# Last stage of a transformer tower: the final layer norm taken four tiles back, its statistics split in two, its epsilon on GpSimd

**Trace summary.** One profiled execution on the slowest core, in us unless ns is written; L12 is line 12 of the kernel. 1 busy time (PEld: TensorE's weight loads), 2 busy tenths in 40 slices (PEclk: granted clock), 3 DMA queues, 4 the chain that ended last, 5 costly groups with the idle time before them and its releaser, 6 DMA issues. The chain is left out here.

```text
span 1482.2 us, 38071 instructions
## 1 busy us (share of the span) xinstructions
PE 1268.9 (86%) x13888; PEld 922.4 (62%) x13889; DVE 1009.9 (68%) x2057; ACT 790.8 (53%) x1518; POOL 490.7 (33%) x642
## 2 busy tenths in 40 slices
PE   5799999996866559999999999999841799999698
PEld 3577777774233337888788788888631444444476
DVE  4888888886876446777777777777659244444377
ACT  3355555553887534555555555555420466565365
POOL 2223333331626301221211212112114466666233
PEclk9899999997887788999999999999965799999799
DMA  7020200000000555333334343433327233334596
GB/s 307 2 87 2 87 2 2 2 2 2 0 1 1 152 118 142 94 94 98 94 104 113 98 118 98 121 94 94 98 95 298 69 135 131 134 127 133 174 249 182
DMA packets 176279, 146.55 MB, mean 99 GB/s; under 512 B 139904, under 2 KB 149248, under 8 KB 174976
## 3 DMA queue, kind: packets, MB, share of 16 engines
q1 hardware_dynamic: 165904, 115.15, 26.8%
q0 software_dynamic: 9216, 28.32, 5.6%
q10 hardware_dynamic: 1008, 0.98, 0.2%
HBM read 91.47 MB, written 52.95 MB: 97 GB/s over the span
## 5 line engine op out<-in xcount | busy, mean ns | idle before, releaser
L1224 POOL TENSOR_TENSOR normed<-probs,inv 128x512 f32<-128x512 f32 x64 | 66.7, 1043 | 431.8 <-DVE inv L1308 431.8
L1323 DVE TENSOR_TENSOR oT_lo<-ps_o,oT_hi 64x256 bf16<-64x256 f32 x256 | 107.9, 422 | 98.0 <-ACT oT_hi L1189 95.5
L85 PE MATMUL ps_p<-h1T_hi,wqkv_hi 128*128 128x256 bf16 x512 | 142.1, 278 | 7.9 <-DVE h1T_lo L1253 6.4
L86 PE MATMUL ps_p<-h1T_lo,wqkv_hi 128*128 128x256 bf16 x512 | 141.4, 276 | 0.0
L87 PE MATMUL ps_p<-h1T_hi,wqkv_lo 128*128 128x256 bf16 x512 | 141.3, 276 | 0.0
L1144 ACT COPY qkv<-ps_p 64x512 f32<-64x512 f32 x128 | 73.6, 576 | 89.2 <-PE ps_p L87 88.5
L1783 ACT COPY ps_eu<-bias_e 128x1024 f32 x72 | 73.1, 1017 | 89.7 <-DVE g L1820 81.3
L1859 PE MATMUL ps_eu<-we_hi,xT_hi 128*128 x288 | 110.8, 385 | 5.6 <-issue 2.8
L1189 ACT CAST oT_hi<-ps_o 64x256 bf16<-64x256 f32 x256 | 93.9, 367 | 39.7 <-PE ps_o L1447 37.5
L1859 PE MATMUL ps_eu<-we_lo,xT_hi 128*128 x288 | 110.2, 383 | 0.0
L1859 PE MATMUL ps_eu<-we_hi,xT_lo 128*128 x288 | 110.2, 383 | 0.0
(11 more groups left out here) (287 smaller groups left out, 3734.6 us busy)
## 6 DMA issues: line engine op xcount, KB each, us to landing
value_rows<-v_tok SPq DMA_DIRECT2D x128, 128.0 KB, 2.5
v_in<-value_rows SPq DMA_DIRECT2D x32, 512.0 KB, 4.1
pair_g<-gated_rows SPq DMA_DIRECT2D x32, 512.0 KB, 4.7
patches<-patches_in SPq DMA_DIRECT2D x3, 3072.0 KB, 10.6
ew_f<-we_in SPq DMA_DIRECT2D x16, 512.0 KB, 4.3
expert_weights<-ew_hi SPq DMA_DIRECT2D x17, 256.0 KB, 2.0
expert_weights<-ew_lo SPq DMA_DIRECT2D x17, 256.0 KB, 2.4
qkv<-fold_in SPq DMA_DIRECT2D x2, 2048.0 KB, 18.4
```

The costliest lines, as they stand in the source:

```text
L85: nc.tensor.matmul(out, sh, mh, start=first and k == 0, stop=False)
L86: nc.tensor.matmul(out, sh, ml, start=False, stop=False)
L1323: ins = nc.vector.tensor_tensor(lo[q, pp], src[64 * pp:64 * pp + 64, ip], hi[q, pp], ALU.subtract)
```

**Old kernel.**

| | us |
|---|---|
| median of three runs | 1481.16 |
| the profiled execution's own time | 1483.96 |
| its span | 1482.2 |
| TensorE busy, share of the span | 1268.9, 86% |
| VectorE busy, share | 1009.9, 68% |
| ScalarE busy, share | 790.8, 53% |
| GpSimd busy, share | 490.7, 33% |
| first load of the last stage starts in the chain of waits | 1387.32 |

**Reference program.**

```python
def _layernorm(x, axis=-1, eps=1e-05):
    m = jnp.mean(x, axis=axis, keepdims=True)
    v = jnp.var(x, axis=axis, keepdims=True)
    return (x - m) / jnp.sqrt(v + eps)

for e in range(E):
    h = jnp.einsum('btd,hd->bth', x, W1[e]) + b1[e]
    a, b = jnp.split(h, 2, axis=-1)
    g = a * jax.nn.sigmoid(b)
    eo = jnp.einsum('bth,dh->btd', g, Wo) + bo
    out = out + eo * comb[..., e:e + 1]
...
h = _layernorm(h + _L1_ffn_ref(h, ...), axis=-1)
```

**Change tried.** ScalarE normalises tile t-4 in step t, where it took t-3. VectorE's statistics are split: the first pass over tile t-2 stays at the end of step t, and the aggregation, now of tile t-3, stands between `mixed` and the lower half of tile t-1. Epsilon is added by GpSimd. `mv`, `rstd` and `shift` have four buffers each, where they had two; `final` keeps two. All steps of all engines are written out, where the middle ones ran in a loop.

```diff
+def one_by_one(step, n):
+    for t in range(n):
+        step(t, t % 4, t // 4)
...
-        mv = [sb(f"c_mv{u}", [P, 2]) for u in range(2)]
-        rstd = [sb(f"c_rstd{u}", [P, 1]) for u in range(2)]
-        shift = [sb(f"c_shift{u}", [P, 1]) for u in range(2)]
+        mv = [sb(f"c_mv{u}", [P, 2]) for u in range(4)]
+        rstd = [sb(f"c_rstd{u}", [P, 1]) for u in range(4)]
+        shift = [sb(f"c_shift{u}", [P, 1]) for u in range(4)]
...
-                in_fours(sp, step, N, OUT_BACK)
+                one_by_one(step, N + OUT_BACK)
...
-                    if on(t - 3, N):
-                        normalise(t - 3, (place - 3) % 4, 2 * four + place // 2 - (1 if place % 2 else 2))
+                    if on(t - 4, N):
+                        normalise(t - 4, place, 2 * four + place // 2 - 2)
...
             @block.vector
...
+                    if on(t - 3, N):
+                        statistics(t - 3, (place - 3) % 4)
                     if on(t - 1, N):
...
                     if on(t - 2, N):
-                        statistics(t - 2, (place - 2) % 4)
+                        first_statistics(t - 2, (place - 2) % 4)
+
+                def first_statistics(t, place):
+                    wait(dve, s["c_down"], t + 1)
+                    nc.vector.bn_stats(stats[place % 2][:, :], ps_y[place][:, :]).then_inc(s["c_var"], 1)
 
                 def statistics(t, place):
-                    u = place % 2
-                    wait(dve, s["c_down"], t + 1)
-                    nc.vector.bn_stats(stats[u][:, :], ps_y[place][:, :]).then_inc(s["c_var"], 1)
                     wait(dve, s["c_var"], 2 * t + 1)
-                    wait_apart(dve, s["c_final"], t - 1)
-                    nc.vector.bn_aggr(mv[u][:, :], stats[u][:, :]).then_inc(s["c_var"], 1)
-                    wait_apart(dve, s["c_var"], 2 * t + 2)
-                    nc.vector.tensor_scalar(rstd[u][:, :], mv[u][:, 1:2], EPS, None, ALU.add).then_inc(s["c_eps"], 1)
+                    wait_apart(dve, s["c_rstd"], 2 * t - 6)
+                    nc.vector.bn_aggr(mv[place][:, :], stats[place % 2][:, :]).then_inc(s["c_var"], 1)
...
             @block.gpsimd
...
-                    if on(t - 2, N):
-                        root(t - 2, u)
+                    if on(t - 3, N):
+                        root(t - 3, (place - 3) % 4)
...
+                def root(t, place):
+                    r, x = rstd[place], mv[place]
+                    wait(pool, s["c_final"], t - 3)
+                    wait_apart(pool, s["c_var"], 2 * t + 2)
+                    nc.gpsimd.tensor_scalar(r[:, :], x[:, 1:2], EPS, None, ALU.add).then_inc(s["c_eps"], 1)
                     wait_apart(pool, s["c_eps"], t + 1)
...
```

More of the change, by code:

```diff
@@ L1953, in normalise @@
                     wait(act, s[f"c_out{u}"], 16 * pair)
-                    nc.scalar.activation(final[u][:, :], ps_y[place][:, :], ACT.Identity, scale=rstd[u][:, 0:1], bias=shift[u][:, 0:1]
+                    nc.scalar.activation(final[u][:, :], ps_y[place][:, :], ACT.Identity, scale=rstd[place][:, 0:1],
+                                         bias=shift[place][:, 0:1]
                                          ).then_inc(s["c_final"], 1)
-                in_fours(act, step, N, 3)
+                one_by_one(step, N + 4)
             @block.vector
@@ L1974, in step @@
                     if on(t - 2, N):
-                        statistics(t - 2, (place - 2) % 4)
+                        first_statistics(t - 2, (place - 2) % 4)
+                def first_statistics(t, place):
+                    wait(dve, s["c_down"], t + 1)
+                    nc.vector.bn_stats(stats[place % 2][:, :], ps_y[place][:, :]).then_inc(s["c_var"], 1)
                 def statistics(t, place):
-                    u = place % 2
-                    wait(dve, s["c_down"], t + 1)
-                    nc.vector.bn_stats(stats[u][:, :], ps_y[place][:, :]).then_inc(s["c_var"], 1)
                     wait(dve, s["c_var"], 2 * t + 1)
-                    wait_apart(dve, s["c_final"], t - 1)
-                    nc.vector.bn_aggr(mv[u][:, :], stats[u][:, :]).then_inc(s["c_var"], 1)
-                    wait_apart(dve, s["c_var"], 2 * t + 2)
-                    nc.vector.tensor_scalar(rstd[u][:, :], mv[u][:, 1:2], EPS, None, ALU.add).then_inc(s["c_eps"], 1)
-                in_fours(dve, step, N, 2)
+                    wait_apart(dve, s["c_rstd"], 2 * t - 6)
+                    nc.vector.bn_aggr(mv[place][:, :], stats[place % 2][:, :]).then_inc(s["c_var"], 1)
+                one_by_one(step, N + 3)
             @block.gpsimd
@@ L1991, in step @@
                 def step(t, place, four):
-                    u = place % 2
-                    if on(t - 2, N):
-                        root(t - 2, u)
-                def root(t, u):
+                    if on(t - 3, N):
[5 more added lines that the diff above has]
+                    nc.gpsimd.tensor_scalar(r[:, :], x[:, 1:2], EPS, None, ALU.add).then_inc(s["c_eps"], 1)
                     wait_apart(pool, s["c_eps"], t + 1)
-                    nc.gpsimd.tensor_tensor(rstd[u][:, :], rstd[u][:, :], neg_half[:, :],
-                                            ALU.pow).then_inc(s["c_rstd"], 1)
+                    nc.gpsimd.tensor_tensor(r[:, :], r[:, :], neg_half[:, :], ALU.pow).then_inc(s["c_rstd"], 1)
                     wait_apart(pool, s["c_rstd"], 2 * t + 1)
-                    nc.gpsimd.tensor_scalar(shift[u][:, :], mv[u][:, 0:1], rstd[u][:, 0:1], -1.0,
+                    nc.gpsimd.tensor_scalar(shift[place][:, :], x[:, 0:1], r[:, 0:1], -1.0,
                                             ALU.mult, ALU.mult).then_inc(s["c_rstd"], 1)
-                in_fours(pool, step, N, 2)
+                one_by_one(step, N + 3)
             @block.tensor
@@ L2031, in down @@
                                   for k in range(FC)], first=False).then_inc(s["c_down"], 1)
-                in_fours(pe, step, N, 1)
+                one_by_one(step, N + 1)
 def _rows(w, chunks):
```

**Effect.** Change in run time: -0.74%.

The changed kernel takes 1472.03 us (median of six runs, 1469.62 to 1472.91) against 1481.99 us for the kernel before (six runs, 1481.09 to 1485.69): a ratio of 0.9926, 95% interval 0.9913 to 0.9939, so 10.0 us less. The profiled spans differ by more, 1482.2 against 1469.5 us, mostly because the profiled execution of before, at 1483.96 us, lay 2.0 us above its median.

A forecast was written before the change was run, and what follows sets the result against it. The prediction took a two-tile loop through statistics, shift, normalise and mix to bound the last stage. Saving 5.4 us over some 27 tiles, less a 0.3 us longer tail, gave 1476.0 us, range 1471.5 to 1480.6.

The forecast's parts named there:

- the sum's main term: Last stage: a tile falls from about 2.5 to 2.3 us, so 0.2 us for each of some 27 tiles, 5.4 us.
- The wait that the forecast named: Last stage: ScalarE stands 22.0 us ahead of its normalisations, 15.7 of them for GpSimd's shift, in a loop over two tiles.
- ScalarE's wait for GpSimd's shift as the bound: Last stage: 15.7 us of ScalarE's idle time; the change gives the shift about one tile more before ScalarE asks for it.
- TensorE as the next bound: Last stage: once the loop is cut, TensorE bounds; early in the stage one tile's transposes started 2.18 us after the last's.
- VectorE's remaining work near it: Last stage: VectorE loses epsilon, about 0.25 us a tile, and its remaining work is near TensorE's 2.18 us.
- The idle time ahead of the mix: Last stage: VectorE stands 7.2 us ahead of the mix, most of it put down to waiting for ScalarE.
- 26 mixes in a window of 65 us: Steady part of the last stage before the change: 26 mixes start in 65 us, read as about 2.5 us a tile.
- The tail of 0.3 us: End of the last stage: the tail gets longer by the slower epsilon on GpSimd, an estimated 0.3 us.
- Stores easing: Last stage, two output buffers: the wait eases because a later normalise lets the store go out ahead of the next load.
- What would have made it slower: Last stage: the strongest way to the other side, stores not easing, kernel at 1486 us; slower had a chance of 0.09.
- Stores at 4.67 us for both buffers: Last stage: with issue 5.45 us for two tiles, 2.72 a tile, so 27 tiles cost 5 us more; slower 0.09.
- a share of 0.99 at 262 GB/s: DMA engines before the change: if a real ceiling, 655 KB a tile need 2.5 us and little is won.

**Why the direction was right and the gain twice the forecast.**

The forecast was 1476.0 us, 5.2 us less; measured were 1472.03 us, 10.0 us less than the 1481.99 of before. The step that failed is the sum's main term, 0.2 us for each of 27 tiles, which was sized at half of what it came to. The wait that the forecast named was a bound, but a second one of the same length stood beside it, VectorE's own string in the loop, which the forecast did not take for one.

- **The main cause.** Two bounds of nearly the same length held a tile at 2.57 us in the twenty tiles of the loop, and the gain came from removing both. One was a round over two tiles: statistics, epsilon, power, shift, ScalarE's normalisation, the next scaled row, the next mix; with the steps written out alone it still took 2.55 us a tile (mixes from 1389.9 to 1468.8 us, 31 steps). The other was VectorE's own string of mix, lower half, statistics, aggregation and epsilon; with what the loop adds to it (its register work and branch, which no run tells apart) it took 2.57 us a tile once ScalarE no longer waited. Either alone left the other: normalising four tiles back alone took 1479.0 us and writing the steps out alone 1482.7, against 1482.0 for the kernel before. The 3.0 us that normalising four tiles back won alone fell to the tiles that both kernels have written out; the twenty tiles of the loop took 51.3 us before and 51.4 with it. Both together took 1474.1 us, and the whole change, which shortens VectorE's string in two ways, 1472.0, with TensorE busy for all of 1423 to 1441 us.

- **ScalarE's wait for GpSimd's shift as the bound: right, but half of it.** With the normalisation four tiles back alone, ScalarE's idle time ahead of it went from 13.4 us (1410 to 1450 us) to none in the same stretch. The forecast then went straight to TensorE as the next bound, at 2.18 us, and called VectorE's remaining work near it. It was, but only because the change also took aggregation and epsilon apart and wrote the steps out: without these, in the loop, VectorE's string took 2.57 us. Either of the two was about enough: normalising four tiles back with the steps written out took 1474.1 us, and the whole change with the loop kept 1473.7. The writing out got no term in the forecast at all. The idle time ahead of the mix, which the forecast took for a wait for ScalarE, was partly this string's own: at the end of a turn of the loop VectorE stood 0.53 us also where it waited for nobody.

- **The mis-sized term: 0.2 us for each of 27 tiles.** Before, 26 mixes in a window of 65 us were read as 2.5 us a tile; but 26 starts make 25 steps, and from the first to the last of them (1405.47 to 1469.54 us) it was 2.56 us. From the first mix of the stage to its last it was 80.2 us for 31 steps, 2.59. After, 2.3 us was assumed although the trace of before already showed TensorE at 2.18; it became 2.18 in the steady part and 2.20 from first to last. So it was 0.39 us for 31 steps, 12.0 us in the traces. The medians differ by 10.0; the profiled execution of before lay 2.0 us above its median.

- **The tail of 0.3 us, for epsilon on the slower GpSimd: right in kind, smaller.** The way from the last aggregation to the last normalisation took 1.61 us before (1477.84 to 1479.45) and 1.74 after (1465.10 to 1466.84), so 0.13 us more; epsilon takes 0.22 us on GpSimd and took 0.15 on VectorE.

- **Stores easing: right, and not the cause.** The store now goes out ahead of the next load, its median time to landing fell from 4.0 to 3.3 us, and ScalarE waits 2.4 us for stores where it waited 6.3. But with four output buffers and the steps written out, and the normalisation still three tiles back, the kernel took 1481.7 us against 1483.0, at 2.54 us a tile: ScalarE's waits for stores were gone, and the shift took over the wait.

- **What would have made it slower did not come.** Stores at 4.67 us for both buffers were the way to 1486 us; the waits for stores shrank instead. Nor were the DMA engines at a ceiling with a share of 0.99 at 262 GB/s: the same engines moved 317 GB/s at 0.97 in the changed kernel.

**What to carry to other kernels.**

Work out the length of every round per tile, each engine's in-order string with its gaps among them, before naming one of them the bound: where two are within a few per cent, as 2.55 and 2.57 us here, removing one shows nothing or a third of the gain and is easily dropped as useless. A step that measures nothing alone (steps written out: +0.7 us) can be worth 5 us behind another. Take the period from the starts of two instructions and the steps between them, not from a count in a window, and take the floor that the trace itself shows on its fast stretch. Before an idle gap is put down to another engine, look when that engine was done.

**What the hardware showed unexpectedly.**

The loop costs an engine more where its string is tight than its shares suggest. Between epsilon and the mix VectorE started 0.11 us apart with the steps written out, and 0.68 us apart (1430.32 to 1431.00) where a turn of the loop ended, with nothing to wait for.

GpSimd's power of 128 values took 548 ns on average with the normalisation four back in the loop, and 937 ns with the steps written out. GpSimd and VectorE in the latter kernel, from its timeline:

```profile
1431.19 0.75 DVE L1972 SCALAR_TENSOR_TENSOR c_mixed<-pair_g,share,c_first 128x512 f32<-128x512 f32 x1
...
1431.39 0.96 POOL L2003 TENSOR_TENSOR c_rstd<-c_rstd,neg_half 128x1 f32<-128x1 f32 x1 [0.82 <-DVE c_rstd L1991]
```

It began 0.2 us into the mix and ended 0.41 us after it. In all these runs the powers that began 0.10 us or more into a mix took 0.96 to 1.06 us, and those that began within 0.04 us of its start, ahead of it or clear of it took 0.55 to 0.57. The Trainium skill ("SBUF — State Buffer", section "Who interferes with whom") says that a VectorE instruction with two inputs in SBUF contends with a GpSimd instruction that reads SBUF, and the mix is one; the trace agrees, with 0.96 us for the power begun 0.2 us into a mix against 0.55 clear of one. It cost no time here, since the normalisation came later still. With the steps written out and the normalisation still three tiles back it did lie in the round that held the stage, in every second tile: there two mixes lay 5.06 us apart (1423.60 to 1428.66) with a power of 0.96 us between them. Without the extra 0.41 us that round would have taken 2.33 us a tile, an estimate from these rows. So part of why writing out alone won nothing may be this longer power; no run tried it.
